# Macaron block on eight cores: attention's order of work, filling matmuls, and two units with split operands

## The chip, the cores and the metric

One Trainium2 chip, eight cores, the same program on each. The time is that of the slowest core in device microseconds, from one launch. Each core has TensorE (PE, with its weight loads as PEld), VectorE (DVE), ScalarE (ACT), GpSimd (POOL) and SyncE (SP, which issues most DMAs); each engine works through its own queue in order, and semaphores join them.

## The reference

Three blocks follow one another over x of shape (2, 1024, 128), each with a layernorm in front and a residual:

```python
x = x + 0.5 * ffn(layernorm(x))
x = x + attn(layernorm(x))
x = x + 0.5 * ffn(layernorm(x))
```

`ffn` is a mixture of four experts, each 128 -> 512 -> 128 with an exact Gelu; a router takes the two best of four per row, and their softmax weights the outputs (plus constants of the experts not taken). `attn` has one head, with x itself as query, key and value: softmax over the 1024 keys, probabilities under 0.01 set to zero, the rest scaled to sum to one and multiplied with x; the sum of what was set to zero times the row sums of a matrix W is added.

## The kernel before, in words

Two batches of 1024 rows lie on four cores each. Every core computes the first feed-forward and the attention's keys for all 1024 rows of its batch (eight tiles of 128 rows), but queries, attention output and second feed-forward only for its own 256 rows (two own tiles, numbered 0 and 1).

The first feed-forward runs in 32 units (`UNITS`). A unit is a piece of an expert's hidden layer of 128 x 512 numbers: the up-matmuls (`up`, three matmuls with operands split in a high and a low part of a 32-bit round format), the Gelu on ACT (`gelu`), and the down-matmuls (`down`). A unit in `DIRECT` has one Gelu, which writes the plain fp32 hidden layer, and a plain fp32 down-matmul (line 481). Any other unit gets its hidden layer split: ACT runs the Gelu twice (line 692 for the rounded high part, 696 for the full one in PSUM), DVE subtracts (line 1024, `split`), and `down` runs three matmuls (lines 484 to 486). For the units in `HI_ON_VECTOR`, DVE makes the high part too. PE issues the up-matmuls three units (`LAG`) ahead of the down-matmuls; four banks of PSUM hold units, so `up(u)` waits until unit u - 4 has been read.

The attention begins at line 632. The keys come in three parts (`PARTS`): part 0 (four tiles), part 1 (two tiles) and END (the last two). For each part PE transposes the normalised rows (`normed_T`, line 556), ACT copies them out (`aT_copy`), and PE computes the scores of both own tiles (`scores(c, q)`: part c, own tile q, line 566). ACT takes the exponentials in `EXP_ORDER` (`exp`, line 755). DVE then forms the threshold from the sums (`threshold`, line 1124) and zeroes what lies under it (`keep`, line 1131) in pieces (`PIECES`: three for tile 0, two for tile 1); PE transposes each piece (`kept_T`, line 573), ACT copies it (`keptT_copy`), PE multiplies it with the rows (`attend`, line 583). DVE adds the share set to zero (`attention_vacuum`, line 1159) and the output (`attention_out`, line 1166) and starts the next layernorm (`own_norm_start`; POOL computes the power, line 861; DVE `normalise`, line 913).

The second feed-forward begins with a transpose of own tile 0 (`x_T`, line 497), a copy out of PSUM (`x_hi`, on ACT), and plain fp32 up-matmuls of three units for that tile (`own_ups(0)`, line 424), then the same for tile 1; the later units use split operands (lines 404 to 410) once `x_hi` and DVE's `x_lo` have made them, and rows go down at line 445. DVE's router of the own rows (`router_rank`, `router_choice`) lies in its queue between them.

Every engine's order is written out by hand as the order of the calls in its block. At the start of the kernel 13 matmuls on a tile of zeros (`warm_up`, line 590) run before the data are there.

Of the kernel before, what the change touches and what calls it, by code (L numbers as in the profile page):

```python
# [11 lines left out]
P = 128  # L12
# [22 lines left out]
def build(nc, data, out):  # L35
# [56 lines left out]
    ADDS = [1, 3, 4, 5, 6]  # L92
    ADDS_OF_FIRST = 4

    OWN_EARLY = 3
    OWN_AHEAD = 2
    OWN_TANH = 2

    DIRECT = {0, 1, 2, 3, 5, 7}
    HI_ON_VECTOR = {14, 17, 20, 23, 26}  # L100

    def width(C):
# [20 lines left out]
    with ExitStack() as ctx:  # L123
# [141 lines left out]
        def xT_ps_of(part):  # L265

            bank = (prep_ps[:], y_ps[:, 2, :], prep_ps[:], y_ps[:, 1, :], y_ps[:, 1, :])[part]
            return bank[:, 0:X_PARTS[part][1] * P]
# [14 lines left out]
        def part_of(part, transposed):  # L283

            first, n = X_PARTS[part]
            return transposed[:, first * P:(first + n) * P]
# [27 lines left out]
            bank = (y_ps[:, 0, :], prep_ps[:])[q] if c == END else h_ps[:, OT * q + c, :]  # L314
            return bank[:, 0:PARTS[c][1] * P]

        SCORE_ORDER = [(c, q) for c in range(NPART) for q in range(OT)]
        EXP_ORDER = [(0, 0), (0, 1), (1, 0), (END, 0), (1, 1), (END, 1)]

        def scored(c, q):  # L320
# [7 lines left out]
        def piece_count(q, i):  # L328

            return len(PIECES[0]) * q + i + 1  # L330
# [52 lines left out]
        def _(pe):  # L383
# [105 lines left out]
            def x_T(part):  # L489

                first, n = X_PARTS[part]
                if part == OWN_PART - 1:
                    pe.wait_ge(router, 2)
                tiles_before = first if part < OWN_PART else NT + first
                for t in range(n):
                    pe.wait_ge(ffn_norm.y_done, tiles_before + t + 1)
                    last = transpose(xT_ps_of(part)[:, t * P:(t + 1) * P], ffn_normed[:, first + t, :], ident[:])
                last.then_inc(xT_ps, 1)
# [60 lines left out]
            def scores(c, q):  # L559

                pe.wait_ge(aT_done, c + 1)
                if c < END:
                    pe.wait_ge(h_gelu, FFN1_UNITS - NBUF + OT * q + c + 1)
                    if OT * q + c == END_BANK:
                        pe.wait_ge(gated, OWN_SHARE)
                mm(scores_at(c, q), aT[:, q * P:(q + 1) * P], aT[:, keys(c)], start=True, stop=True).then_inc(score_ps, 1)  # L566

            def kept_T(q, i):

                pe.wait_ge(kept_done, piece_count(q, i))  # L570
                first, end = PIECES[q][i]
                for at in range(first, end, P):
                    last = transpose(piece_ps(q, i)[:, at - first:at - first + P], kept[:, q, at:at + P], ident[:])  # L573
                last.then_inc(keptT_ps, 1)

            def attend(q, i):
                pe.wait_ge(keptT_done, piece_count(q, i))
                first, end = PIECES[q][i]
                if i == 0:
                    pe.wait_ge(w_sum_done, 1)  # L580
                    pe.wait_ge(exp_done, OT * NPART)
                for at in range(first, end, P):
                    last = mm(att_ps(q), keptT[:, q, at:at + P], aN[:, at // P, :], start=(at == 0), stop=(at + P == N))  # L583
                if end == N:
                    last.then_inc(att_ps_done, 1)

            def warm_up(count):

# [44 lines left out]
                scores(c, q)  # L633
            normed_T(1)
            W_row_sums()
            for q in range(OT):
                scores(1, q)
            normed_T(END)
            for q in range(OT):
                scores(END, q)  # L640
            kept_T(0, 0)
            kept_T(0, 1)
            attend(0, 0)
            kept_T(0, 2)
            attend(0, 1)
# [1 line left out]
            attend(0, 2)  # L647
            kept_T(1, 1)
            attend(1, 0)
            attend(1, 1)  # L650

            x_T(OWN_PART)
            own_ups(0)
            x_T(OWN_PART + 1)
            rows_bank_free(OWN_SHARE)
# [15 lines left out]
        def _(act):  # L671
            def copy(dst, src):
                return nc.scalar.activation(dst, src, ACT.Copy)
# [25 lines left out]
            def early_gelu(u, t):  # L699

                _, _, ks, _, n, _ = UNITS[u]
                b = u % NBUF
                if t < OT - 1:
                    act.wait_ge(own_up, u - FFN1_UNITS + 1)
                else:
                    act.wait_ge(h_up, u + 1)
                for i, k in enumerate(ks):
                    cols = slice(i * n + t * P, i * n + (t + 1) * P)
                    last = nc.scalar.activation(h_full[:, b, cols], h_ps[:, b, cols], ACT.Gelu, bias=b1_col[:, k:k + 1])
                last.then_inc(own_gelu if t < OT - 1 else h_gelu, 1)  # L710

            def x_hi(part):
                act.wait_ge(xT_ps, part + 1)
                if part < OWN_PART:
                    copy(part_of(part, xT_hi), xT_ps_of(part)).then_inc(xT_hi_done, 1)
                else:
                    t = part - OWN_PART
                    copy(part_of(part, own_xT), xT_ps_of(part)).then_inc(own_xT_done, 1)
                    act.wait_ge(own_xT_done, t + 1)
                    copy(part_of(part, own_hi), part_of(part, own_xT)).then_inc(xT_hi_done, 1)  # L720

            def tanh(g):
                act.wait_ge(router, router_ops(g + 1) - 1)
# [34 lines left out]
            def keptT_copy(q, i):  # L758
                act.wait_ge(keptT_ps, piece_count(q, i))
                first, end = PIECES[q][i]  # L760
                copy(keptT[:, q, first:end], piece_ps(q, i)).then_inc(keptT_done, 1)
# [48 lines left out]
            exp(1, 0)  # L810
            exp(END, 0)
            exp(1, 1)
            keptT_copy(0, 0)
            exp(END, 1)
            for i in range(1, len(PIECES[0])):
                keptT_copy(0, i)
            for i in range(len(PIECES[1])):
                keptT_copy(1, i)
            load_gelu_table()
            x_hi(OWN_PART)  # L820
            for u in range(OWN_AHEAD):
                early_gelu(FFN1_UNITS + u, 0)
            x_hi(OWN_PART + 1)
            for u in range(OWN_AHEAD, OWN_EARLY):
                early_gelu(FFN1_UNITS + u, 0)
            for u in range(OWN_EARLY):
                early_gelu(FFN1_UNITS + u, 1)
                if u == OWN_TANH:
                    tanh(OWN_G)
# [67 lines left out]
        def _(dve):  # L897
# [12 lines left out]
            def normalise(norm, dst, part, first, n):  # L910
                dve.wait_ge(norm.rstd_done, part)
                for t in range(first, first + n):
                    ve.tensor_scalar(dst[:, t, :], X[:, t, :], norm.mean_var[:, t, 0:1], norm.rstd[:, t:t + 1],  # L913
                                     ALU.subtract, ALU.mult).then_inc(norm.y_done, 1)

            def shift_of_norm():

# [209 lines left out]
            def keep(q, i):  # L1127
                if i == 0:
                    dve.wait_ge(thresh_done, q + 1)
                first, end = PIECES[q][i]  # L1130
                ve.scalar_tensor_tensor(out=kept[:, q, first:end], in0=expS[:, q, first:end], scalar=Z_thresh[:, q:q + 1],
                                        in1=expS[:, q, first:end], op0=ALU.is_ge, op1=ALU.mult,
                                        accum_out=kept_part[:, q, i:i + 1]).then_inc(kept_done, 1)

            def full_sum(q):

                one = slice(q, q + 1)
                ve.tensor_tensor(Z[:, one], Z_part[:, q, END:END + 1], Z_early[:, one], ALU.add).then_inc(att_small[q], 1)
                dve.wait_ge(att_small[q], 1)
                ve.reciprocal(inv_Z[:, one], Z[:, one]).then_inc(att_small[q], 1)  # L1140
# [21 lines left out]
            def attention_out(q):  # L1162
                dve.wait_ge(att_vac, q + 1)
                dve.wait_ge(att_small[q], 7)
                dve.wait_ge(att_ps_done, q + 1)
                ve.scalar_tensor_tensor(out=X[:, q, :], in0=att_ps(q), scalar=inv_den[:, q:q + 1], in1=X[:, q, :],
                                        op0=ALU.mult, op1=ALU.add).then_inc(att_out, 1)

            def own_norm_start(q):

                dve.wait_ge(att_out, q + 1)
                norm_stats(ffn_norm, q, 1)
                norm_var(ffn_norm, q, 1, NT + q)
# [108 lines left out]
            kept_sums(0)  # L1282
            attention_vacuum(0)
            keep(1, 1)
            attention_out(0)
            own_norm_start(0)
            full_sum(1)
            kept_sums(1)
            attention_vacuum(1)
            normalise(ffn_norm, ffn_normed, OWN_PART + 1, 0, 1)  # L1290
            attention_out(1)
            own_norm_start(1)
            x_lo(OWN_PART)
            normalise(ffn_norm, ffn_normed, OWN_PART + 2, 1, 1)
            router_rank(OWN_G)
            x_lo(OWN_PART + 1)
            router_choice(OWN_G)
# [53 lines left out]
```

## Time and profile before

| | before |
|---|---|
| median of the runs shown | 94.37 us (94.36 to 94.37, 3 runs) |
| profiled execution: time, span of the slowest core (core 3) | 94.38 us, 92.6 us |
| spans of the cores 0 to 7 | 90.8, 90.9, 92.0, 92.6, 90.8, 90.7, 90.3, 90.7 us |
| mean granted TensorE clock | 1.000, on core 2 0.981, on core 3 0.980 |
| busy on core 3: PE, DVE, ACT, POOL | 85.8 (93%), 64.7 (70%), 57.8 (62%), 20.5 us (22%) |
| chain that ended last, by engine | PE 89%, DVE 4%, ACT 3%, issue 1% |

The span runs from a core's first to its last instruction; the time has what lies around it too. The granted clock is given as a share of the full 2.4 GHz, so 0.50 is 1.2 GHz. Busy times of PE hold the tail of a matmul, so matmuls that follow one another overlap in the timeline: their pitch is read from the chain. A plain fp32 matmul shows as two records. The chain names at each step what released it.

### The profile page before, as it was taken

How to read it: one execution, taken by the hardware profiler on the slowest of the kernel's cores; microseconds unless marked ns; L12 is line 12 of the kernel's file. 1: busy time of each engine (PE TensorE's matmuls, PEld its weight loads, DVE VectorE, ACT ScalarE, POOL GpSimd, SP SyncE). 2: the span in 40 equal slices, each digit the busy share in tenths (PEclk: the TensorE clock that was granted, in tenths of full speed). 3: DMA queues.
4: the chain of work that ended last, by engine and by line, in shares of the span. 5: the costliest groups of instructions: out<-in, count | busy, mean ns of one | idle time of the engine just before them, and what ended most of it. 6: DMA issues, size and time to landing. Idle time of an engine off the chain costs nothing.

```text
span 92.6 us, 1487 instructions; the slowest of 8 cores (90.3 to 92.6 us)
## 1 busy us (share of the span) xinstructions
PE 85.8 (93%) x489; PEld 72.5 (78%) x489; DVE 64.7 (70%) x222; ACT 57.8 (62%) x126; POOL 20.5 (22%) x33
## 2 busy tenths in 40 slices
PE   3999999999999999999999999996579979999990
PEld 3777998857688888888888989954369959999980
DVE  2564559779979995989989789962486482785241
ACT  0713998548787777769686657466442588786400
POOL 5140450910000484825230013070000021000000
PEclk9999999999999999999999999999975999999999
DMA  2979920008500017600000000000000000000001
GB/s 50 192 227 305 296 97 0 0 18 234 219 0 4 0 28 234 198 0 0 0 0 7 0 0 0 0 0 0 0 4 7 0 0 0 0 0 7 0 0 57
DMA packets 2719, 5.05 MB, mean 55 GB/s; under 512 B 536, under 2 KB 1432, under 8 KB 2456
## 3 DMA queue, kind: packets, MB, share of 16 engines
q1 hardware_dynamic: 2136, 4.56, 17.7%
q10 hardware_dynamic: 576, 0.41, 1.6%
q8 instruction: 4, 0.07, 0.4%
q14 instruction: 3, 0.02, 0.1%
HBM read 4.80 MB, written 0.16 MB: 54 GB/s over the span
## 4 chain that ended last, share of the span: by engine, by line
PE 89%; DVE 4%; ACT 3%; issue 1%; DVEq 0%
PE y_ps L445 11%; PE h_ps L410 10%; PE h_ps L404 10%; PE h_ps L407 9%; PE h_ps L590 6%; PE y_ps L484 6%; PE y_ps L481 6%; PE y_ps L486 6%; PE y_ps L485 6%; PE h_ps L424 3%; PE h_ps L566 3%; PE y_ps L583 3%; PE h_ps L573 2%; PE prep_ps L510 1%; PE h_ps L445 1%
## 5 line engine op out<-in xcount | busy, mean ns | idle before, releaser
L1024 DVE TENSOR_TENSOR h_lo<-h_ps,h_hi 128x512 fp32r<-128x512 f32 x22 | 15.1, 686 | 3.2 <-ACT h_ps L696 2.9
L692 ACT ACTIVATE h_hi<-h_ps,w_in_sb 128x512 fp32r<-128x512 f32 x17 | 11.7, 690 | 7.1 <-PE h_ps L410 7.0
L404 PE MATMUL h_ps<-xT_hi,w_hi 128*128 128x512 f32 (+1 forms) x40 | 15.6, 391 | 0.0
L696 ACT ACTIVATE h_full<-h_ps,w_in_sb 128x256 f32<-128x256 f32 (+1 forms) x28 | 12.3, 496 | 4.7 <-PE h_ps L410 4.7
L696 ACT ACTIVATE h_ps<-h_ps,w_in_sb 128x512 f32<-128x512 f32 x22 | 14.5, 657 | 0.8 <-PE h_ps L410 0.8
L410 PE MATMUL h_ps<-xT_lo,w_hi 128*128 128x512 f32 (+1 forms) x40 | 14.2, 356 | 0.0
L407 PE MATMUL h_ps<-xT_hi,w_lo 128*128 128x512 f32 (+1 forms) x40 | 13.9, 348 | 0.0
L445 PE MATMUL y_ps<-w_raw,h_full 128*128 128x128 f32 x88 | 11.2, 275 | 0.0
L445 PEld LDWEIGHTS y_ps<-w_raw,h_full 128*128 128x128 f32 x88 | 10.5, 191 | 0.0
L484 PE MATMUL y_ps<-h_hi,w_lo 128*128 128x512 f32 x22 | 9.1, 414 | 0.2 <-issue 0.2
L404 PEld LDWEIGHTS h_ps<-xT_hi,w_hi 128*128 128x128 f32 x40 | 7.5, 188 | 1.9 <-issue 0.5
L410 PEld LDWEIGHTS h_ps<-xT_lo,w_hi 128*128 128x128 f32 x40 | 7.5, 187 | 1.8 <-DVE xT_lo L929 0.7
L407 PEld LDWEIGHTS h_ps<-xT_hi,w_lo 128*128 128x128 f32 x40 | 7.5, 188 | 1.6 <-issue 0.5
L485 PE MATMUL y_ps<-h_lo,w_hi 128*128 128x512 f32 x22 | 8.7, 396 | 0.0
L486 PE MATMUL y_ps<-h_hi,w_hi 128*128 128x512 f32 x22 | 8.7, 396 | 0.0
L843 POOL TENSOR_TENSOR w_lo<-w_in_sb,w_hi 128x512 fp32r<-128x512 f32 x3 | 3.9, 1288 | 17.9 <-DVE y_sum L1038 12.6
L590 PE MATMUL h_ps<-warm 128*128 128x512 f32 x13 | 5.9, 625 | 1.5 <-DVE warm L1175 1.5
L861 POOL TENSOR_TENSOR ffn_rstd<-ffn_mean_var,neg_half 128x2 f32<-128x2 f32 (+2 forms) x5 | 3.6, 716 | 16.5 <-DVE ffn_mean_var L907 16.5
L1086 DVE SCALAR_TENSOR_TENSOR X<-y_ps,row_gates,X 128x128 f32<-128x128 f32 x11 | 3.4, 343 | 4.2 <-PE y_ps L445 3.9
L481 PE MATMUL y_ps<-h_full,w_raw 128*128 128x256 f32 (+1 forms) x20 | 6.1, 421 | 0.0
L848 POOL TENSOR_TENSOR w_lo<-w_raw,w_hi 128x512 fp32r<-128x512 f32 x4 | 5.1, 1284 | 3.6 <-DVE ffn_normed L913 3.2
L590 PEld LDWEIGHTS h_ps<-warm 128*128 128x128 f32 x13 | 4.0, 326 | 2.3 <-DVE warm L1175 1.5
(156 smaller groups left out, 167.2 us busy)
## 6 DMA issues: line engine op xcount, KB each, us to landing
gate_all<-gate_dram SPq DMA_DIRECT2D x2, 1024.0 KB, 5.9
w_raw<-data SPq DMA_DIRECT2D x4, 256.0 KB, 8.6
w_in_sb<-data SPq DMA_DIRECT2D x3, 256.0 KB, 8.8
X<-data SPq DMA_DIRECT2D x2, 128.0 KB, 2.9
X<-data SPq DMA_DIRECT2D x1, 256.0 KB, 8.3
w_in_sb<-data ACTq DMA_DIRECT2D x1, 136.0 KB, 4.4
w_in_sb<-data ACTq DMA_DIRECT2D x1, 128.0 KB, 2.8
const_in<-data ACTq DMA_DIRECT2D x1, 70.0 KB, 6.4
```

Source lines behind the costliest of these rows:

```text
L404: mm(ps, hi, hi_x, start=True, stop=False)
L407: mm(ps, lo, hi_x, start=False, stop=False)
L410: last = mm(ps, hi, lo_x, start=False, stop=True)
L445: last = mm(rows_ps(share, t), h_full[:, u % NBUF, i * n + t * P:i * n + (t + 1) * P], w2_raw[:, k, :], start=(k % HT == 0 and (t == 0 or ...
L481: last = mm(ps, w2_raw[:, k, :], h_full[:, b, cols], start=start, stop=stop)
L484: mm(ps, w2_lo[:, k, :], hi, start=start, stop=False)
L485: mm(ps, w2_hi[:, k, :], lo, start=False, stop=False)
L486: last = mm(ps, w2_hi[:, k, :], hi, start=False, stop=stop)
L590: mm(h_ps[:, NBUF - 1, :], warm[:, 0:P], warm[:], start=True, stop=True)
L692: nc.scalar.activation(h_hi[:, b, cols], h_ps[:, b, cols], ACT.Gelu, bias=b1_col[:, k:k + 1])
L696: last = nc.scalar.activation(full[:, b, cols], h_ps[:, b, cols], ACT.Gelu, bias=b1_col[:, k:k + 1])
L1024: ve.tensor_tensor(h_lo[:, b, :], h_ps[:, b, :], h_hi[:, b, :], ALU.subtract).then_inc(h_lo_done, 1)
```

## The change

The sixth and the eighth unit of the first feed-forward leave `DIRECT` and so take the path with split operands. In the attention, PE transposes the END keys ahead of the scores of part 1, and the scores of part 1 and END follow by own tile; ACT runs its last exponential ahead of all copies of kept scores; the first `attend` of tile 0 waits for the row sums of W alone and no longer for all exponentials, which the first `attend` of tile 1 waits for. Five matmuls on the tile of zeros stand after the scores, two after the second transpose of kept scores. The last `attend` is cut, and its last matmul comes behind the transpose of own tile 0. DVE, not ACT, copies that transpose out of PSUM; ACT's rounding of both own tiles comes behind its early Gelus of tile 0, and DVE's low part of tile 0 behind the normalising of tile 1. DVE's small sums of tile 1 move ahead of the normalising of tile 0.

```diff
-    DIRECT = {0, 1, 2, 3, 5, 7}
+    WARM_FOR_MASK, WARM_FOR_COPY = 5, 2
+    DIRECT = {0, 1, 2, 3}
...
-        SCORE_ORDER = [(c, q) for c in range(NPART) for q in range(OT)]
+        SCORE_ORDER = [(0, q) for q in range(OT)] + [(c, q) for q in range(OT) for c in range(1, NPART)]
...
-            def attend(q, i):
-                pe.wait_ge(keptT_done, piece_count(q, i))
-                first, end = PIECES[q][i]
+            def attend(q, i, *part):
+                first, end = part or PIECES[q][i]
+                if first == PIECES[q][i][0]:
+                    pe.wait_ge(keptT_done, piece_count(q, i))
                 if i == 0:
-                    pe.wait_ge(w_sum_done, 1)
-                    pe.wait_ge(exp_done, OT * NPART)
+                    pe.wait_ge(*((w_sum_done, 1) if q == 0 else (exp_done, OT * NPART)))
...
+            def keep_warm(count):
+                for _ in range(count):
+                    mm(y_ps[:, 1, 0:OT * P], warm[:, 0:P], warm[:, 0:OT * P], start=True, stop=True)
...
             normed_T(1)
             W_row_sums()
-            for q in range(OT):
-                scores(1, q)
             normed_T(END)
-            for q in range(OT):
-                scores(END, q)
+            for c, q in SCORE_ORDER[OT:]:
+                scores(c, q)
+            keep_warm(WARM_FOR_MASK)
             kept_T(0, 0)
             kept_T(0, 1)
+            keep_warm(WARM_FOR_COPY)
             attend(0, 0)
...
             attend(1, 0)
-            attend(1, 1)
-
+            attend(1, 1, N // 2, N - P)
             x_T(OWN_PART)
+            attend(1, 1, N - P, N)
+
             own_ups(0)
...
+            def own_copy(t):
+                act.wait_ge(xT_ps, OWN_PART + t + 1)
+                copy(part_of(OWN_PART + t, own_xT), xT_ps_of(OWN_PART + t)).then_inc(own_xT_done, 1)
+
+            def own_round(t):
+                act.wait_ge(own_xT_done, t + 1)
+                part = OWN_PART + t
+                copy(part_of(part, own_hi), part_of(part, own_xT)).then_inc(xT_hi_done, 1)
...
             exp(1, 1)
-            keptT_copy(0, 0)
             exp(END, 1)
-            for i in range(1, len(PIECES[0])):
-                keptT_copy(0, i)
-            for i in range(len(PIECES[1])):
-                keptT_copy(1, i)
+            for q in range(OT):
+                for i in range(len(PIECES[q])):
+                    keptT_copy(q, i)
             load_gelu_table()
-            x_hi(OWN_PART)
             for u in range(OWN_AHEAD):
                 early_gelu(FFN1_UNITS + u, 0)
-            x_hi(OWN_PART + 1)
+            own_copy(1)
             for u in range(OWN_AHEAD, OWN_EARLY):
                 early_gelu(FFN1_UNITS + u, 0)
+            for t in range(OT):
+                own_round(t)
...
+            def first_own_copy():
+                dve.wait_ge(xT_ps, OWN_PART + 1)
+                ve.tensor_copy(part_of(OWN_PART, own_xT), xT_ps_of(OWN_PART)).then_inc(own_xT_done, 1)
...
             keep(1, 1)
+            full_sum(1)
             attention_out(0)
             own_norm_start(0)
-            full_sum(1)
             kept_sums(1)
+            normalise(ffn_norm, ffn_normed, OWN_PART + 1, 0, 1)
+            first_own_copy()
             attention_vacuum(1)
-            normalise(ffn_norm, ffn_normed, OWN_PART + 1, 0, 1)
             attention_out(1)
             own_norm_start(1)
+            normalise(ffn_norm, ffn_normed, OWN_PART + 2, 1, 1)
             x_lo(OWN_PART)
-            normalise(ffn_norm, ffn_normed, OWN_PART + 2, 1, 1)
             router_rank(OWN_G)
```

## Rows read from the trace of the kernel before

**Rows 1.** Span and mean granted clock of the slowest core.
```profile
core 3: 92.6 us, clock 0.980
```
**Rows 2.** Chain that ended last, core 3: start us, length us, what.
```profile
20.88 0.86 PE y_ps L481 x2
...
26.30 0.23 PE y_ps L484
...
44.39 0.23 PE y_ps L484
```
**Rows 3.** Timeline of ACT, core 3: start, length, work, wait before it and releaser.
```profile
17.28 0.60 ACT L673 ACTIVATE xT_hi<-prep_ps 128x512 fp32r<-128x512 f32 x1 [1.21 <-PE prep_ps L497]
...
20.91 0.69 ACT L692 ACTIVATE h_hi<-h_ps,w_in_sb 128x512 fp32r<-128x512 f32 x1 [1.30 <-PE h_ps L410]
```
**Rows 4.** Timeline of DVE, core 3, first feed-forward.
```profile
19.04 0.69 DVE L1024 TENSOR_TENSOR h_lo<-h_ps,h_hi 128x512 fp32r<-128x512 f32 x1 [1.09 <-ACT h_ps L696]
...
26.04 0.69 DVE L1024 TENSOR_TENSOR h_lo<-h_ps,h_hi 128x512 fp32r<-128x512 f32 x1 [0.47 <-ACT h_ps L696]
...
42.41 0.69 DVE L1024 TENSOR_TENSOR h_lo<-h_ps,h_hi 128x512 fp32r<-128x512 f32 x1
```
**Rows 5.** Windows of PE, core 0: stretch, length, busy (records), clock, DMA share, GB/s.
```profile
64.00:68.00 4.00, 2.07 (x9) 1.00 0.00 0
```
**Rows 6.** Windows of PE, core 3, same columns.
```profile
64.00:68.00 4.00, 2.28 (x11) 1.00 0.00 0
68.00:72.00 4.00, 3.74 (x19) 0.57 0.03 6
```
**Rows 7.** Timeline of PE, core 3, attention and own feed-forward.
```profile
66.89 0.84 PE L573 MATMUL h_ps<-ident,kept 128*128 128x128 f32 x4 [0.98 <-DVE kept L1131]
...
69.09 1.06 PE L573 MATMUL h_ps<-ident,kept 128*128 128x128 f32 x4
...
75.98 1.60 PE L424 MATMUL h_ps<-own_xT,w_in_sb 128*128 128x128 f32 x12 [0.37 <-ACT own_xT L673]
```
**Rows 8.** Timeline of PE, core 0, the same stretch.
```profile
66.68 0.84 PE L573 MATMUL h_ps<-ident,kept 128*128 128x128 f32 x4 [0.98 <-DVE kept L1131]
...
68.57 0.60 PE L573 MATMUL h_ps<-ident,kept 128*128 128x128 f32 x4
...
74.20 1.60 PE L424 MATMUL h_ps<-own_xT,w_in_sb 128*128 128x128 f32 x12 [0.37 <-ACT own_xT L673]
75.64 0.27 PE L497 MATMUL y_ps<-ident,ffn_normed 128*128 128x128 f32 x1
```
**Rows 9.** Timeline of ACT, core 0, attention.
```profile
63.06 0.20 ACT L755 ACTIVATION_READ_ACCUMULATOR expS<-h_ps 128x1 f32 x1
64.13 0.38 ACT L673 ACTIVATE aT<-y_ps 128x256 f32<-128x256 f32 x1 [0.86 <-PE y_ps L556]
...
67.15 0.38 ACT L673 ACTIVATE keptT<-h_ps 128x256 f32<-128x256 f32 x1 [1.01 <-PE h_ps L573]
67.44 0.38 ACT L755 ACTIVATE expS<-prep_ps 128x256 f32<-128x256 f32 x1
```
**Rows 10.** Timeline of DVE, core 0, attention and own norm.
```profile
62.34 0.35 DVE L913 TENSOR_SCALAR aN<-X,att_mean_var,att_rstd 128x128 f32<-128x128 f32 x1 [0.45 <-POOL att_rstd L861]
...
65.88 0.21 DVE L1124 TENSOR_SCALAR Z_thresh<-Z_part,Z_early 128x1 f32<-128x1 f32 x1 [0.81 <-ACT expS L755]
...
68.01 0.21 DVE L1124 TENSOR_SCALAR Z_thresh<-Z_part,Z_early 128x1 f32<-128x1 f32 x1 [0.24 <-ACT expS L755]
...
70.07 0.74 DVE L1131 SCALAR_TENSOR_TENSOR kept<-expS,Z_thresh 128x512 f32<-128x512 f32 x1
...
73.11 0.34 DVE L913 TENSOR_SCALAR ffn_normed<-X,ffn_mean_var,ffn_rstd 128x128 f32<-128x128 f32 x1
73.51 0.35 DVE L1166 SCALAR_TENSOR_TENSOR X<-prep_ps,inv_den,X 128x128 f32<-128x128 f32 x1
...
75.08 0.35 DVE L913 TENSOR_SCALAR ffn_normed<-X,ffn_mean_var,ffn_rstd 128x128 f32<-128x128 f32 x1 [0.25 <-POOL ffn_rstd L861]
```
**Rows 11.** Costliest groups, core 3: line, engine, tiles, count; busy, mean; idle, releaser.
```profile
L1086 DVE SCALAR_TENSOR_TENSOR X<-y_ps,row_gates,X 128x128 f32<-128x128 f32 x11 | 3.4, 343 | 4.2 <-PE y_ps L445 3.9
```

More of the change, by code:

```diff
@@ L713, in x_hi @@
                 act.wait_ge(xT_ps, part + 1)
[L714 to L720, printed above, removed]
+                copy(part_of(part, xT_hi), xT_ps_of(part)).then_inc(xT_hi_done, 1)
+            def own_copy(t):
[5 more added lines that the diff above has]
+                copy(part_of(part, own_hi), part_of(part, own_xT)).then_inc(xT_hi_done, 1)
             def tanh(g):
```

## Prediction

> **What bounds the kernel now.** I first read the granted clock and span of each core. Core 3 ends last, at 92.6 us with a mean clock of 0.980 [rows 1]; core 2 reads 0.981, the other six 1.000 and spans of 90.3 to 90.9. So the time is set by a core whose TensorE clock fell. The windows by stage say where: on core 3 PE is granted 1.00 from 64 to 68 us, when it is busy for 2.28 of 4 us, and 0.57 on average from 68 to 72, when it has work nearly all the time [rows 6]: it waits, the clock falls to 1.2 GHz, and the attention's second half runs at that. Core 0 was idle as much before (2.07 of 4 busy) and kept 2.4 GHz [rows 5].
>
> The price comes from two points of the program that both cores pass. At the first transposes of the kept scores (L573) core 3 is 0.21 behind core 0 (66.89 against 66.68). At the first own up-matmuls (L424) it is 1.78 behind (75.98 against 74.20) [rows 7, 8]. So the low clock costs 1.57. In between a group of four transposes takes 1.06 on core 3 and 0.60 on core 0 [rows 7, 8].
>
> Then the chain of waits and the timelines. Outside the attention nearly every step of the chain is PE, at its pitch and without a wait: there, only less PE work helps. In the attention the end passes through ACT, DVE, POOL and PE in turn. So I work the attention out on core 0, which has no fallen clock in it, and add core 3's 0.21 at the end.
>
> **The split units.** Plain fp32 costs PE 0.86 for a unit (two records), split operands cost three matmuls of 0.23, which is 0.69 or 0.70 [rows 2]. Two units give 2 x 0.16 = 0.33. Added are one Gelu (some 0.6) on ACT and one subtraction (some 0.6) on DVE for each. ACT's two lie ahead of the waits of 1.21 at 17.28 and 1.30 at 20.91 [rows 3], and vanish in them. DVE's first lies in its wait of 1.09 at 19.04; its second pushes the splits behind it and is down to some 0.1 after the wait of 0.47 at 26.04 [rows 4]. PE's need of the two new operands comes later: the unit's down-matmuls start at 20.88 [rows 2] and its subtraction would end near 18.6. The second half of this stage has DVE nearly full, so PE could overtake it. The tightest unit I found is split by 43.10 and used at 44.39 [rows 2, 4]: 1.29 of slack, of which PE's lead takes 0.33 and DVE's lag 0.1. So I take 0.33. If that cover were gone, each late split would stall PE by what it is late, two of 0.6 at worst: the ends are a gain of 0.33 and a loss of 0.9, and I stay near the first, as the rows show idle time.
>
> **The score order.** The transposes of the last two key tiles now go ahead of the scores of part 1. The last tile is normalised by 62.69 (62.34 + 0.35) [rows 10]; transposing takes 0.4, but ACT reads out the exp before until 63.26 (63.06 + 0.20), so ACT's copy starts there and not at 64.13 [rows 9]: 0.87 earlier. What follows it, END's scores, their exp and the threshold, keeps its distances, except that PE has part 1's first score to finish, which fits beside the copy. So the first threshold goes from 65.88 to 65.0 [rows 10].
>
> **The exp that stood behind a copy.** The last exp of tile 1 ran at 67.44 [rows 9], behind a copy of transposed scores that itself waited for PE. It now runs in its place near 65.5. Two waits go: PE's first attend no longer needs it, and DVE's second threshold, which waited 0.24 for it at 68.01 [rows 10]. What is late next is DVE itself: from the first threshold (65.88) to the second keep of tile 1 (70.07) it spends 4.19, without that wait 3.95. Then come 0.75 for the keep and 0.3 for the full sum that was moved ahead. So tile 0's output can be added at 65.0 + 3.95 + 1.05 = 70.0, and PE has finished its attend by some 69.6.
>
> **The own norm.** From adding a tile's output to the start of its normalising is 1.57 (73.51 to 75.08, with POOL's power inside) [rows 10]. So tile 0 is normalised at 71.6 and not at 73.11; tile 1's small sums run inside POOL's time. From there to the first own up-matmul is 1.09 (73.11 to 74.20) [rows 8, 10], through a transpose and a copy. The copy moves from ACT to DVE. No row shows DVE's copy of this shape; its operations of 128x128 beside it take 0.34 and 0.35 [rows 10], and what is left of the 1.09 for ACT's is some 0.3, so the change is between -0.1 and +0.1; I take 0. The own up-matmuls start at 72.7 (1.5 earlier), and the last piece of tile 1's attend, held back on purpose, fills PE's wait ahead of them. ACT's table load, which ends by 72.5, is no longer near anything, as its Gelu starts at 73.4.
>
> But this is not what arrives at the end. Behind the DVE copy, which waits for PE's transpose and holds DVE's queue with it, stands tile 1: its vacuum part (0.27), its output at 72.9 against 73.51, its normalising at 74.5 against 75.08 [rows 10]. PE has finished the up-matmuls at 74.1 (they take 1.44, 74.20 to 75.64) and waits for tile 1's transpose until 74.85; it was PE that was late there, at 75.64 [rows 8]. So 0.8 of the 1.5 arrives. Behind that PE ran from one matmul to the next until its last one, and its order is the same. ACT's later rounding of the own tiles delays DVE's router by some 0.2, as the low part of tile 0 now waits in front of it; that lies beside PE's work, and DVE's additions at the end mostly wait for PE (3.9 of 4.2 idle) [rows 11].
>
> **The filling matmuls.** Five of 128x256 at half of the 0.23 [rows 2], 0.12 each, 0.6 in all, start as the last score is issued (65.1) and end at 65.7. The first transposes can start 0.55 to 0.8 after the threshold (65.88 to 66.68) [rows 8, 10], at 65.8. Two more (0.24) fit into the 0.47 between the first transposes and their copy. At 1.2 GHz each would take twice that, 0.6 and 0.24 more, of which some 0.5 would be on the path. I take 0.
>
> **The clock.** In the stretch in which core 3 was busy for 2.28 of 4 us, my schedule leaves gaps of some 0.3, 0.1, 0.2 and 0.15; before, the longest alone is 0.98 [rows 8]. The matmuls between are the same, in less time, with 0.84 of filling. I take it that no core falls, and 1.57 comes back on core 3.
>
> Of this the Trainium skill speaks against me. On core 0 the transposes run at 0.11 each in a stretch granted 1.00 [rows 8]; TensorE: Matmul & The Clock Gate, Part 4 (PE-mode transpose), says that in transpose mode the full clock does not engage. By that rule the stretch, half of whose matmuls are transposes, would fall as before, and the time would be 93.3. Core 0's row is against the rule, core 3's [rows 7] could be read for it.
>
> **Sum.** Core 3: 92.6 - 1.57 - 0.33 - 0.8 = 89.9. Around the span of this execution lie 94.38 - 92.6 = 1.78, so 91.7. Its own 94.38 is 0.01 above the median of the runs, 94.37.
>
> **Rivals.**
> (a) The clock falls again on some core, in the same place or in the new wait of 0.75 ahead of tile 1's transpose. For: six cores with the same idle time kept the clock and two did not, so it hangs on little. Against: fewer and shorter gaps. It costs what it cost, 1.57: 93.3.
> (b) The clock holds, but DVE, fuller by two splits, cannot follow PE's 0.33, and the DVE copy holds tile 1 up so that only half of the 0.8 arrives: 91.7 + 0.33 + 0.4 = 92.4.
> (c) Slower than before: the clock falls and stays down into the own feed-forward, where PE never waits. Core 3's low stretch was some 3.2 long and cost 1.57, so 0.49 for each us. Slower than 94.57 needs 94.57 - 91.7 = 2.9 of loss, a low stretch of 5.9 us; at 7 us it would be 95.1. Nothing in rows 1 to 8 shows one so long.
> (d) The change does not do what it says: the fillers run before the gap and not in it, as the transposes wait for DVE. Then the reordering alone stands, which is (a) in time.
>
> **How the numbers follow.** The forecast has 0.76, (a) with (d) 0.14, (b) 0.06, (c) 0.04. The forecast's own errors (DVE's copy, a semaphore here and there, the split units) are some 0.4 either way. For 8 in 10 the range goes from 91.0 to 93.3, where (b) and about half of (a) lie inside. What this measurement can tell from no change is about 0.2% (0.2 us). Faster takes all but (c) and a small overlap of (a) with a split stage that loses: 0.94; same 0.02; slower 0.04.
>
> **What would show it.** Granted clock 1.00 on all cores from 62 to 76, or else rival (a). In the first feed-forward, 0.70 in place of 0.86 for the sixth and eighth unit, and every stage boundary up to 60 us 0.33 earlier; the lead gone by then shows (b). ACT's copy of the last keys ahead of the second batch of scores, the last exp ahead of all copies of kept scores, and no wait of PE's attend on an exp. A PE wait of some 0.75 ahead of the second own transpose: without it my last term is too small, and the time is nearer to 91. The prediction is wrong if the slowest core has a clock of 1.000 and still takes over 92.5.

## The result and the profile after

The changed kernel takes 91.64 us (median of 5 runs, 91.59 to 91.9). The kernel before took 94.37 in 5 runs beside it (94.36 to 94.47). The ratio is 0.9716 with a 95% interval of 0.9698 to 0.9734: the change saves 2.7 us, and 91.7 us was predicted.

The profiled execution of after took 91.9 us, its span 90.1 on core 3. All eight cores read a mean granted clock of 1.000, where two read 0.98 before [rows 1]:

```profile
core 0: 89.6 us, clock 1.000
...
core 3: 90.1 us, clock 1.000
```

The windows of PE on core 3 of after (stretch, length, busy with records, clock, DMA share, GB/s) answer to [rows 6], where PE was busy for 2.28 of the first 4 us and was granted 0.57 in the next 4:

```profile
64.00:68.00 4.00, 4.00 (x27) 1.00 0.02 6
68.00:72.00 4.00, 4.00 (x36) 1.00 0.00 0
```

The split units, in after's chain that ended last, core 3 (start, length, what). Three matmuls of 0.23 stand where one of the two plain units of 0.86 stood [rows 2]:

```profile
21.23 0.23 PE y_ps L487
21.47 0.23 PE y_ps L488
21.70 0.23 PE y_ps L489
```

The two waits of ACT in which the added Gelus were to vanish were 1.21 and 1.30 [rows 3]. In after's timeline of ACT on core 3 each has lost about the 0.6 of one Gelu:

```profile
17.63 0.60 ACT L682 ACTIVATE xT_hi<-prep_ps 128x512 fp32r<-128x512 f32 x1 [0.63 <-PE prep_ps L500]
...
21.27 0.69 ACT L701 ACTIVATE h_hi<-h_ps,w_in_sb 128x512 fp32r<-128x512 f32 x1 [0.75 <-PE h_ps L413]
```

DVE's waits of 1.09 and 0.47 [rows 4] have become 0.53 and nothing, in after's timeline of DVE on core 3:

```profile
19.39 0.69 DVE L1040 TENSOR_TENSOR h_lo<-h_ps,h_hi 128x512 fp32r<-128x512 f32 x1 [0.53 <-ACT h_ps L705]
...
26.33 0.68 DVE L1040 TENSOR_TENSOR h_lo<-h_ps,h_hi 128x512 fp32r<-128x512 f32 x1
```

For stretches I use two fixed points of the program on core 0: the transposes of the expert sum (L529 before, L532 after) open the attention, and the transpose of the second own tile (L497 before, L500 after) closes it. The first opens in the kernel before, on PE, at:

```profile
57.00 0.60 PE L529 MATMUL y_ps<-ident,y_sum 128*128 128x128 f32 x4
```

and the second comes at 75.64 [rows 8]: 18.64 us. In after PE's timeline on core 0 has:

```profile
56.70 0.60 PE L532 MATMUL y_ps<-ident,y_sum 128*128 128x128 f32 x4
...
64.51 0.94 PE L593 MATMUL y_ps<-warm 128*128 128x256 f32 x5
65.41 0.84 PE L576 MATMUL h_ps<-ident,kept 128*128 128x128 f32 x4
66.01 0.48 PE L593 MATMUL y_ps<-warm 128*128 128x256 f32 x2
66.32 0.71 PE L586 MATMUL y_ps<-aN,keptT 128*128 128x128 f32 x4
...
71.59 0.39 PE L586 MATMUL prep_ps<-aN,keptT 128*128 128x128 f32 x2
72.14 1.60 PE L427 MATMUL h_ps<-own_xT,w_in_sb 128*128 128x128 f32 x12 [0.16 <-DVE own_xT L930]
74.35 0.33 PE L500 MATMUL y_ps<-ident,ffn_normed 128*128 128x128 f32 x1 [0.61 <-DVE ffn_normed L924]
```

That is 17.65: the attention is 0.99 shorter on a core whose clock never fell. It opens 0.30 earlier, while the first matmul of 128x512 starts at 12.54 on this core in both kernels: that is the split units. The wait of 0.98 ahead of the first transposes [rows 8] is filled. Behind the attention core 0 takes as long as before to its end (90.8 - 75.64 = 15.16 before, 89.6 - 74.35 = 15.25 after), so what is won here arrives, but for 0.1.

In DVE's timeline on core 0 of after, the lines that answer to [rows 10]:

```profile
64.61 0.21 DVE L1140 TENSOR_SCALAR Z_thresh<-Z_part,Z_early 128x1 f32<-128x1 f32 x1 [0.70 <-ACT expS L767]
...
66.42 0.21 DVE L1140 TENSOR_SCALAR Z_thresh<-Z_part,Z_early 128x1 f32<-128x1 f32 x1
...
68.38 0.74 DVE L1147 SCALAR_TENSOR_TENSOR kept<-expS,Z_thresh 128x512 f32<-128x512 f32 x1
...
71.03 0.35 DVE L924 TENSOR_SCALAR ffn_normed<-X,ffn_mean_var,ffn_rstd 128x128 f32<-128x128 f32 x1 [0.18 <-POOL ffn_rstd L872]
71.80 0.29 DVE L930 COPY own_xT<-y_ps 128x128 f32<-128x128 f32 x1 [0.42 <-PE y_ps L500]
...
72.38 0.35 DVE L1182 SCALAR_TENSOR_TENSOR X<-prep_ps,inv_den,X 128x128 f32<-128x128 f32 x1
...
73.95 0.35 DVE L924 TENSOR_SCALAR ffn_normed<-X,ffn_mean_var,ffn_rstd 128x128 f32<-128x128 f32 x1 [0.66 <-POOL ffn_rstd L872]
```

Take off the 0.30 of lead, and the first threshold is 0.97 earlier than before (65.88), the last keep 1.39 (70.07), tile 0's normalising 1.78 (73.11), tile 1's only 0.83 (75.08). So the edits up to the last keep give 1.39, and between there and tile 1's normalising more than half a microsecond is given back. The experiments look for where, and for what holds the clock.

### The profile page after: what moved, and what is told of

It is laid out like the page before. It is cut to its first block, busy times and chain, and to the rows that moved or that the text cites. A ratio compares the mean times of both kernels' runs of the same rounds, so it can differ in the third digit from the quotient of the medians.

```text
span 90.1 us, 1511 instructions; the slowest of 8 cores (89.1 to 90.1 us)
## 1 busy us (share of the span) xinstructions
PE 84.4 (94%) x498; PEld 71.7 (80%) x498; DVE 65.5 (73%) x225; ACT 58.7 (65%) x127; POOL 20.5 (23%) x33
## 4 chain that ended last, share of the span: by engine, by line
PE 77%; DVE 7%; DMA 5%; issue 4%; ACT 2%; POOLq 1%; POOL 1%; SPq 0%; DVEq 0%
PE y_ps L448 11%; PE h_ps L413 10%; PE h_ps L407 10%; PE h_ps L410 10%; PE y_ps L487 7%; PE y_ps L489 6%; PE y_ps L488 6%; DMA X<-data 5%; PE y_ps L484 4%; DVE kept L1147 3%; PE h_ps L569 2%; PE h_ps L427 2%; ACT expS L767 1%; PE prep_ps L500 1%; PE prep_ps L513 1%
## 5 line engine op out<-in xcount | busy, mean ns | idle before, releaser
L1040 DVE TENSOR_TENSOR h_lo<-h_ps,h_hi 128x512 fp32r<-128x512 f32 x24 | 16.4, 683 | 1.7 <-ACT h_ps L705 1.3
L701 ACT ACTIVATE h_hi<-h_ps,w_in_sb 128x512 fp32r<-128x512 f32 x19 | 13.1, 691 | 6.3 <-PE h_ps L413 6.2
L705 ACT ACTIVATE h_ps<-h_ps,w_in_sb 128x512 f32<-128x512 f32 x24 | 15.8, 658 | 0.8 <-PE h_ps L413 0.8
L407 PE MATMUL h_ps<-xT_hi,w_hi 128*128 128x512 f32 (+1 forms) x40 | 14.8, 370 | 0.0
L705 ACT ACTIVATE h_full<-h_ps,w_in_sb 128x256 f32<-128x256 f32 x26 | 10.9, 481 | 4.4 <-PE h_ps L413 4.4
L487 PE MATMUL y_ps<-h_hi,w_lo 128*128 128x512 f32 x24 | 9.9, 412 | 0.2 <-issue 0.2
L488 PE MATMUL y_ps<-h_lo,w_hi 128*128 128x512 f32 x24 | 9.5, 395 | 0.0
L489 PE MATMUL y_ps<-h_hi,w_hi 128*128 128x512 f32 x24 | 9.5, 395 | 0.0
L598 PE MATMUL h_ps<-warm 128*128 128x512 f32 x13 | 5.4, 583 | 1.5 <-DVE warm L1191 1.5
L872 POOL TENSOR_TENSOR att_rstd<-att_mean_var,neg_half 128x1 f32<-128x1 f32 (+2 forms) x4 | 2.8, 705 | 12.4 <-DVE att_mean_var L918 12.4
```

What stands on the lines that cost most here:

```text
L407: mm(ps, hi, hi_x, start=True, stop=False)
L487: mm(ps, w2_lo[:, k, :], hi, start=start, stop=False)
L488: mm(ps, w2_hi[:, k, :], lo, start=False, stop=False)
L489: last = mm(ps, w2_hi[:, k, :], hi, start=False, stop=stop)
L598: mm(h_ps[:, NBUF - 1, :], warm[:, 0:P], warm[:], start=True, stop=True)
L701: nc.scalar.activation(h_hi[:, b, cols], h_ps[:, b, cols], ACT.Gelu, bias=b1_col[:, k:k + 1])
```

## The experiments

Two theories stood about the clock. A: the filling matmuls are what holds it. B: the new order, with its shorter waits, holds it. A core is said to fall when its mean granted clock reads about 0.98; all others read 0.997 or more. For the time there were the terms of the sum to weigh one by one, and a suspicion that one part of the change loses. What an experiment took is given as its median, and its stretch on core 0 as above. A few executions of several kernels, before among them, were longer by 0.5 to 2 us at a whole clock. In the two of them that have a trace (one without the split units, one with ACT's copy) a first load came late on the slowest core; that it was so in the others too is taken, not shown. They count in the medians and are left out of the ranges in brackets, unless named.

**Without the filling matmuls.**

```
-    WARM_FOR_MASK, WARM_FOR_COPY = 5, 2
+    WARM_FOR_MASK, WARM_FOR_COPY = 0, 0
```

> The changed kernel with its seven filling matmuls taken out, all else as in it. Theory A (the fillers keep the clock): without them PE has waits of some 0.3, 0.7 and 0.2 between the scores and the first attend, the clock falls on one core or more, and the time is near 91.64 + 1.57 = 93.2. Theory B (the reordering alone shortens the waits enough): every core keeps 1.00 from 62 to 76 us and the time stays at 91.6 +- 0.2. If the fillers cost path time, the time would be below 91.6 with a clock of 1.00.

Measured: 91.54 (91.52 to 91.56, and one execution of 93.59 with a whole clock; ratio 0.9726, 0.9616 to 0.9836), no core with a fallen clock in 4 executions of 8 cores. The attention takes 17.66, as with them. PE's wait ahead of the first transposes is back, at 0.55 and not 0.98 (timeline of PE, core 0):

```profile
65.61 0.85 PE L576 MATMUL h_ps<-ident,kept 128*128 128x128 f32 x4 [0.55 <-DVE kept L1147]
```

and its windows on core 3 show PE at 3.38 of 4 us and the clock whole:

```profile
64.00:68.00 4.00, 3.38 (x23) 1.00 0.03 6
68.00:72.00 4.00, 4.00 (x33) 1.00 0.00 0
```

In this order the fillers are not needed, as theory B had it. They cost nothing either.

**The filling matmuls alone, in the kernel before.**

```
+            keep_warm(5)
             kept_T(0, 0)
             kept_T(0, 1)
+            keep_warm(2)
             attend(0, 0)
```

> The kernel before with the seven filling matmuls alone, at the same two places (five after the last score, two after the second transpose of kept scores); its order, waits and fp32 units are as before. Theory A (fillers keep the clock): core 3 and core 2 read 1.00 and the time is 94.37 - 1.57 = 92.8. Theory B (the order did it): the clock falls as before, 94.4. The fillers fit into the waits of 0.98 and 0.53, so neither theory has them cost path time.

Measured: 93.11 (92.82, 92.89, and two of 93.3 in which core 0 took longest, with a whole clock); ratio 0.9893, 0.9817 to 0.9969. No core fell in 4 executions, and the attention keeps its 18.64 (57.23 to 75.87 on core 0). The undisturbed 92.85 against 94.37 is 1.5: the price of the clock by itself. The kernel before shows it without any change: of its two executions without a fallen core one took 92.94, which is 1.4 less (the other, with one core a little late at a whole clock, 93.64). The windows of PE on core 3 of the run with the fillers, and its timeline of PE on core 0:

```profile
64.00:68.00 4.00, 3.12 (x18) 1.00 0.00 0
...
66.91 0.84 PE L573 MATMUL h_ps<-ident,kept 128*128 128x128 f32 x4 [0.39 <-DVE kept L1138]
```

Here theory A was right, and B as it was put down for this run (the clock falls as before) was not. So the fillers alone hold the clock, and the order holds it without them (in a kernel with after's other edits); in both PE's wait ahead of the first transposes is shorter, 0.39 and 0.55 against 0.98. The two gains do not add up to more than one clock.

**Only the two later fillers, in the kernel before** (the same as above without the line with 5).

> The kernel before with only the two later fillers (between the second transpose of kept scores and the first attend), nothing ahead of the first transposes, where the wait of 0.98 stays whole. Theory (it is the sum of the waits in the stretch that lets the clock fall, and two matmuls of 0.24 in all are too little): some cores still fall, 94.4. Rival (any work at that place is enough): no core falls, 92.9.

Measured: 93.06 (92.79 and 92.86 where no core fell, 93.26 with one, 93.73 with two fallen); ratio 0.9874, 0.9825 to 0.9923. That is 3 fallen cores in 32, against 54 in 192 in the 24 executions of the kernel before that stood beside the experiments. Core 5, which fell, in windows of PE:

```profile
64.00:68.00 4.00, 2.51 (x11) 0.91 0.00 0
68.00:72.00 4.00, 4.00 (x25) 0.67 0.03 6
```

Its timeline of PE shows the wait of 0.98 still there, and the transposes after it at 1.06 a group, as core 3's were before [rows 7]:

```profile
66.56 0.88 PE L573 MATMUL h_ps<-ident,kept 128*128 128x128 f32 x4 [0.98 <-DVE kept L1137]
...
68.91 1.06 PE L573 MATMUL h_ps<-ident,kept 128*128 128x128 f32 x4
...
75.31 1.60 PE L424 MATMUL h_ps<-own_xT,w_in_sb 128*128 128x128 f32 x12 [0.36 <-ACT own_xT L679]
```

Core 0 of the same execution, whose clock held:

```profile
66.48 0.85 PE L573 MATMUL h_ps<-ident,kept 128*128 128x128 f32 x4 [0.98 <-DVE kept L1137]
...
74.00 1.60 PE L424 MATMUL h_ps<-own_xT,w_in_sb 128*128 128x128 f32 x12 [0.37 <-ACT own_xT L679]
```

The theory was right that cores still fall, and its time was missed. Fewer fell with 0.24 us of matmul, though in 4 executions alone. At the two points of the prediction core 5 is 0.08 late and then 1.31, so this fall costs 1.23 and not 1.57. That need not be the fillers' doing, as the kernel before has such a fall too. Its core 2, in windows and timeline of PE:

```profile
64.00:68.00 4.00, 2.10 (x9) 0.91 0.00 0
...
66.65 0.91 PE L573 MATMUL h_ps<-ident,kept 128*128 128x128 f32 x4 [0.98 <-DVE kept L1131]
...
75.39 1.60 PE L424 MATMUL h_ps<-own_xT,w_in_sb 128*128 128x128 f32 x12 [0.37 <-ACT own_xT L673]
```

Against core 0's 66.68 and 74.20 [rows 8] that is 0.03 early and then 1.19 late: 1.22. Both cores were granted 0.91 from 64 to 68 already, where core 3 before still had 1.00 [rows 6]: the fall that begins sooner against the program costs less here. With five more fillers, or with the new order, none was seen.

**The split units undone, in after.**

```
-    DIRECT = {0, 1, 2, 3}
+    DIRECT = {0, 1, 2, 3, 5, 7}
```

> The changed kernel with the sixth and eighth unit back in plain fp32. If the term of the sum is right, PE pays 2 x 0.16 again and nothing hides it: 91.64 + 0.33 = 92.0. Rival: DVE, not PE, set the second half of that stage, so the two units cost nothing: 91.6.

Measured: 91.95 (91.84 to 92.01, and 93.32 with a late load; ratio 0.9768, 0.9684 to 0.9852), 0.3 above after. On core 0 of after, from the first 128x512 matmul (12.54) to the transposes of the expert sum (56.70), it is 44.16. Here, on PE:

```profile
12.27 0.45 PE L407 MATMUL h_ps<-xT_hi,w_hi 128*128 128x512 f32 x1
...
56.73 0.60 PE L532 MATMUL y_ps<-ident,y_sum 128*128 128x128 f32 x4
```

44.46, as in the kernel before (12.54 to 57.00). The term is 0.30.

**The old score order, in after.**

```
-    SCORE_ORDER = [(0, q) for q in range(OT)] + [(c, q) for q in range(OT) for c in range(1, NPART)]
+    SCORE_ORDER = [(c, q) for c in range(NPART) for q in range(OT)]
...
+            for q in range(OT):
+                scores(1, q)
             normed_T(END)
-            for c, q in SCORE_ORDER[OT:]:
-                scores(c, q)
+            for q in range(OT):
+                scores(END, q)
```

> The changed kernel with the order of the scores alone put back: part 1's scores of both tiles ahead of the transposes of END. Theory (ACT's copy of END's keys is the first step of a chain that runs to the end without slack): the first threshold comes some 0.97 later, as it stood on core 0, and all of it arrives: 91.6 + 0.97 = 92.6, if the fillers hold the clock. Rival (the chain is bound later, by DVE's or ACT's queue): less than half of it, under 92.1.

Measured: 92.53 (92.46 to 92.81). The attention takes 18.62 (56.15 to 74.77), 0.97 more than in after, and no core fell. The term is 0.97.

**The last exp behind the copy again, in after.**

```
+            keptT_copy(0, 0)
             exp(END, 1)
```

and PE's attend of either tile waits for all exps again.

> The changed kernel with the last exponential back behind the first copy of kept scores, and with the first attend waiting for all exponentials again. Theory: DVE's second threshold (66.42 on core 0) then waits some 0.25 for that exponential, and DVE's chain hands it on: 91.6 + 0.25 = 91.9. Rival (PE's attend, which waits some 0.4 longer, becomes the bound): 92.0 or more; if neither binds: 91.6.

Measured: 92.03 (92.01 to 92.05); the attention takes 18.16, 0.51 more. The timeline of DVE on core 0:

```profile
66.43 0.21 DVE L1143 TENSOR_SCALAR Z_thresh<-Z_part,Z_early 128x1 f32<-128x1 f32 x1 [0.24 <-ACT expS L768]
66.83 0.16 DVE L1157 TENSOR_TENSOR Z<-Z_part,Z_early 128x1 f32<-128x1 f32 x1 [0.19 <-issue]
```

The wait of 0.24 of before is back to the hundredth, but a second one follows it, which the expectation did not have and which the kernel before doesn't show there. The time is the one that the rival gave (PE's first attend becomes the bound), but the rows don't speak for it: tile 0's output, which needs that attend, starts on DVE at 69.65 without a wait for PE. The chain is still DVE's, later by both waits.

**The own norm as before, in after:** DVE's order (full sum of tile 1 behind tile 0's output, tile 1's vacuum ahead of the normalising), ACT copying and rounding each own tile at once, and tile 1's attend whole.

```
+            own_copy(0)
+            own_round(0)
...
-            attend(1, 1, N // 2, N - P)
+            attend(1, 1)
             x_T(OWN_PART)
-            attend(1, 1, N - P, N)
...
-            first_own_copy()
```

> The changed kernel with the part behind the last keep put back as before: DVE's full sum and small sums of tile 1 and its vacuum part stand where they stood, ACT copies own tile 0 out and rounds it at once, the last attend is whole. Theory (from the experiment with ACT's copy: DVE's wait for the transpose held tile 1 up): tile 0 is normalised 0.45 later than in the changed kernel, but tile 1's output comes 0.4 to 0.5 earlier, so PE's second own transpose comes at some 74.05 on core 0 and not 74.35, and the time falls by 0.3 to 91.3: this part of the change costs time. Rival (the part is worth what it gives tile 0): 91.6 + 0.45 = 92.1.

Measured: 91.17 (91.11 to 91.19, and one of 91.89 with a whole clock). The attention closes on PE of core 0 at

```profile
55.98 0.60 PE L532 MATMUL y_ps<-ident,y_sum 128*128 128x128 f32 x4
...
71.79 1.60 PE L427 MATMUL h_ps<-own_xT,w_in_sb 128*128 128x128 f32 x12 [0.37 <-ACT own_xT L680]
73.24 0.33 PE L500 MATMUL y_ps<-ident,ffn_normed 128*128 128x128 f32 x1
```

which is 17.26, 0.39 less than in after. This part of the change loses 0.4. It does what it was written to do: the own up-matmuls start 15.44 after the opening in after (72.14 - 56.70) and 15.81 here (71.79 - 55.98). But PE then waits 0.61 for tile 1, and here it doesn't wait. Tile 1's output on DVE comes 15.68 after the opening in after (72.38), and here at 71.11, 15.13 after it: 0.55 is lost. In after this output follows the copy and the vacuum part on DVE without a wait for PE, and the piece of attend that was held back has ended on PE by 71.98 (71.59 + 0.39). So it is the copy, with its wait of 0.42 for PE's transpose, that holds the output in after; the piece stands 0.40 in front of it.

**A version that keeps the good part:** after with ACT copying the first own tile, right behind its table load, and tile 1's attend whole; DVE's order and the late rounding stay.

```
             load_gelu_table()
+            own_copy(0)
...
-            attend(1, 1, N // 2, N - P)
+            attend(1, 1)
             x_T(OWN_PART)
-            attend(1, 1, N - P, N)
...
-            first_own_copy()
```

> The changed kernel with own tile 0's transpose copied out by ACT (right behind its Gelu table load) and not by DVE, and the last attend not cut. Theory (tile 1's chain binds behind DVE's wait of 0.42 for the transpose): DVE goes on with tile 1's vacuum part at once, tile 1's output moves from 72.38 to some 71.8 on core 0, the second own transpose from 74.35 to 73.8, where PE's own up-matmuls bind it, and the time falls by about 0.5 to 91.1. Rival (ACT's table load, which ends at 72.0, delays the copy and so the up-matmuls and Gelus by as much): 91.6 or a little more.

Measured: 91.02 (90.93 to 91.02, and 91.94 with a late load; ratio 0.9694, 0.9608 to 0.978). The attention takes 17.10. Timeline of DVE on core 0, which now goes through tile 1's vacuum, output and normalising without a wait for PE's transpose:

```profile
71.18 0.35 DVE L923 TENSOR_SCALAR ffn_normed<-X,ffn_mean_var,ffn_rstd 128x128 f32<-128x128 f32 x1 [0.17 <-POOL ffn_rstd L871]
71.44 0.35 DVE L1174 SCALAR_TENSOR_TENSOR X<-w_sum_all,vac_share,X 128x128 f32<-128x128 f32 x1
71.98 0.35 DVE L1181 SCALAR_TENSOR_TENSOR X<-prep_ps,inv_den,X 128x128 f32<-128x128 f32 x1 [0.19 <-PE prep_ps L586]
```

Its copy on ACT comes at 72.05, as soon as the table is loaded and its first use is through, and takes 0.26, beside DVE's 0.29.

**The same without fillers.**

> The changed kernel with ACT's copy of own tile 0 and the whole last attend, and without the seven fillers. If the order alone keeps the clock, as in the run without fillers, it takes what the same kernel with fillers took, 91.0 +- 0.1, with 1.00 on all cores from 62 to 76 us. If the fillers are needed here: one core or more falls, and 92.6.

Measured: 91.09 (90.98 to 91.4), attention 17.09, no core fell. The fillers are free and not needed here either.

**After and that version again, side by side in 5 rounds.**

> The changed kernel once more, to stand beside the next one in the same runs: 91.6, no core's clock falls between 62 and 76 us.

> The changed kernel with ACT's copy of own tile 0 and the whole last attend once more: 91.0, 0.5 to 0.6 under the changed kernel beside it, since tile 1's output no longer stands behind DVE's wait for the transpose. If the first measurement owed its gain to when the loads came, the two are within 0.2.

Measured: after 91.68 (91.51 to 92.16; ratio 0.9731, 0.9693 to 0.9769), the version with ACT's copy 91.25 (91.02 to 91.53; ratio 0.9677, 0.9643 to 0.971). It is faster than both kernels: 0.4 under after in the medians, 0.5 at the fastest. The two intervals overlap, so the medians alone would not settle it; the shorter attention, 0.55 on a core with a whole clock, and the earlier run of the same pair agree with them.

## Why the prediction was right, and where it was not

**The time** came out as forecast, 91.64 against 91.7, and of the three terms two held and one was too small. That the sum is within 0.1 is in part luck: the order gave 0.19 more than its term, and the clock (0.07), the split units (0.03) and the stretch behind the attention (0.1) each gave less.

**The clock term, 1.57,** held: all cores read 1.000, the fillers alone give 1.5, and before without a fall is 1.4 under its median. It is the price of core 3's fall; core 2's was 1.22. What missed is a rival's reasoning. (d) said that without the fillers in the gap the reordering would be "(a) in time", a clock that falls again. The run without fillers has no fall in 32, at a wait of 0.55 in place of 0.98, so the order alone holds the clock. The forecast's own numbers put the wait without fillers at some 0.7 at most (the last score issued at 65.1, the first transposes at 65.8), under the 0.98 of before, and (d) did not price that.

Without any filler the four groups of transposes (the first at 65.61, the last at 69.39 on core 0) take 0.60 to 0.85 each at a granted 1.00, and 16 of the 32 matmul records there are transposes. The Trainium skill (TensorE: Matmul & The Clock Gate, Part 4: PE-mode transpose) says that in transpose mode the full clock does not engage. The trace does not agree for this mixed stretch, and the 93.3 that the prediction worked out by that rule did not come. What a stretch of transposes alone would be granted, no run here shows.

**The split units, 0.33,** held at 0.30: ACT and DVE hid the added work in the waits named, which are shorter by 0.47 to 0.58. Of rival (b) the part that DVE can't follow is out: the lead stands at the opening of the attention. Its other part, a DVE copy that holds tile 1 up, did come, as the own norm below shows.

**The order, 0.8,** was mis-sized: 0.99. Its parts, predicted against measured:

- The score order: 0.87 against 0.97, both at after's first threshold and by the run that puts the old order back. The forecast let ACT's copy of the last keys start when the accumulator's row before it has ended. In after's timeline of ACT, core 0, the copy starts 0.10 after that row has begun, not 0.20:

```profile
62.76 0.20 ACT L767 ACTIVATION_READ_ACCUMULATOR expS<-h_ps 128x1 f32 x1
62.86 0.39 ACT L682 ACTIVATE aT<-y_ps 128x256 f32<-128x256 f32 x1
```

- The exp: 0.24 against 0.42 by the rows of DVE (1.39 at the last keep less 0.97 at the first threshold), and 0.51 by the run that puts it back. Only the wait that the profile printed, 0.24, was priced. On DVE of core 0 the second threshold starts 0.32 after the read-out ahead of it before (67.69 to 68.01), and together with it in after (both 66.42). The steps between that threshold and the keep also close up when nothing is late: 0.39 in after (66.42 to 66.81), 0.47 before (68.01 to 68.48). From there to the last keep 0.02 is left.
- The own norm: the forecast's own numbers hold a loss that it did not state. It had 0.87 + 0.24 = 1.11 by the keeps and let 0.8 arrive, so 0.3 lost; the rows give 1.39 and 0.99, 0.40 lost, and undoing the part gives 0.39. The mechanism stood there (the copy "holds DVE's queue with it"; PE's wait was put at 0.75 and is 0.61), and the copy's own size was right, 0.29. But the 1.5 for tile 0 was written down as a gain of which 0.8 arrives, without asking what the old order of these steps would give in the new place. Tile 1 sets the end there; an edit that brings tile 0 forward and holds tile 1 back loses, although each of its steps does what it says.

0.97 + 0.42 - 0.40 = 0.99, as it must, since all three are read from the same rows. The runs that each undo one part give 0.97, 0.51 and -0.39, which is 1.09: the parts don't quite add up, and the run without the new place of the exp has a wait of 0.19 that before didn't have. The miss of 0.19 in this term and of 0.07 in the clock's are within the 0.4 that was put on the forecast.

**The fillers, 0,** held: 17.65 with them, 17.66 without.

**Behind the attention** the forecast let PE run as before; it loses 0.1 there by core 0's two tails, and DVE's additions at the end wait for PE as they did [rows 11], in after's costliest groups of core 3:

```profile
L1102 DVE SCALAR_TENSOR_TENSOR X<-y_ps,row_gates,X 128x128 f32<-128x128 f32 x11 | 3.4, 343 | 4.2 <-PE y_ps L448 3.9
```

**What stays open.** Which of the waits of before tips the clock isn't settled: the runs took the 0.98 away whole or in part, or put 0.24 of matmuls behind it, and all helped. Why only some cores fall in one execution isn't either. How the 0.4 of the own norm divides between the held-back piece and the copy wasn't taken apart by a run: both runs put back both. An estimate from after's rows: without the copy tile 1's output could start as the piece ends, at some 72.0 and not 72.38, so most of it would be the copy's.

## What to carry to other kernels

Where one core's clock falls after a stretch of waits, price it by two points of the program on a core that fell and on one that didn't, and then shorten the waits: order or filling work each did it here, and the second isn't paid for twice. Work the stage out tile by tile to the tile that ends it, and compare each edit with leaving that edit out, not only with the kernel before: a part that loses can hide in a change that wins. The wait that the profile prints need not be all that stands behind a late step: taking one of 0.24 away gave 0.42.

## What was not expected of the hardware

The fall of the clock is drawn anew in each execution. Of 24 executions of the kernel before, 22 had at least one core near 0.98, and not the same ones each time, 54 of 192 in all. The 22 took 93.5 to 94.94, most of them 94.3 to 94.7, so the median of before is steady because nearly every execution has a fallen core among its eight. Of after and the versions of it without one of its parts, 44 executions, no core fell.

With the clock whole, a late first load named the slowest core in the executions that stand out and have a trace. In the profiled execution of after core 3's second load of X lands late, in its chain (start, length, what):

```profile
1.19 4.72 DMA X<-data
5.93 0.49 DVE ffn_stats L913 x2
```

and core 3 opens the attention at 57.24, the others at 56.21 to 56.91: it is the last one, at 90.1. In the run with the split units undone one execution took 93.32, with a whole clock on every core; on core 5 its chain has

```profile
2.10 10.27 DMA w_raw<-data
```

where these loads land after a median of 7.8 on core 3 of after. I take it that this is what is left of the spread (91.5 to 92.2 in after's two sets of runs); for the executions without a trace that isn't shown. No part of this change touches these loads.
